# Between the layers of a graph-attention kernel: fused scale-and-add, row copies on ScalarE, waits by pairs, one carry round, no zero products

## What was changed

- After a layer's sums, one operation for each block of nodes scales and adds straight out of PSUM; before, one operation scaled all blocks and one for each batch added.
- ScalarE copies the new rows and attention terms out of PSUM, and the three score parts; VectorE did both. VectorE's leaky ReLU writes in place, without the scratch in TB.
- The first two transfers of codes into TB are issued ahead of the store of the table.
- In the maximum by destination both directions are scanned first, each has its carry across the partitions in the same round, and an add-and-max with a mask computed once (reach) brings the carry in. Before, a scan, a carry, a scan, a multiplication, a scan, a carry and a scan followed each other.
- The ring's first group of each turn is released, staged and gathered two tiles at a time, and the last group of a layer is awaited two tiles at a time.
- The product with zeros after every second tile of the aggregation is left out, and four of the seven PSUM banks are cleared ahead of the wait for the weights.

The diff, cut to its core:

```diff
--- before.py
+++ after.py
...
@@ -570,14 +579,15 @@
             sp.dma_start(x_d, flat(X)).then_inc(x_saved, 16)
 
             for l in range(NL):
-                store_table(l, TA)
-
                 first = l * (SG + 2)
                 def lo_group(g, place):
                     sp.dma_start(lo_ring[place], lo_d[bass.ds(g * GT * 2 * P, GT * 2 * P)].partition_broadcast(P)).then_inc(lo_landed[place], 16)
-                sp.wait_ge(parts_ready, l + 1)
+                sp.wait_ge(tb_free, l + 1)
+                for g in range(LR // 2):
+                    lo_group(g, g)
+                store_table(l, TA)
                 sp.wait_ge(table_written, 16 * (1 + len(STORES) * (l + 1)))
-                for g in range(LR):
+                for g in range(LR // 2, LR):
                     lo_group(g, g)
                 with sp.Fori(0, SG // LR - 1) as i:
                     for u in range(LR):
@@ -672,11 +682,35 @@
                         act.wait_ge(mid_mm, (l - 2) * NT3 + q - 1)
                     elif q >= 2:
                         act.wait_ge(row_mm, l * NT3 + q - 1)
-                    nc.scalar.copy(xt_ring[:, t % 2, 0:n * P], ps[:, t % 2, 0:n * P]).then_inc(turned_copied, 1)
+                    nc.scalar.copy(xt_ring[:, q % 2, 0:n * P], ps[:, q % 2, 0:n * P]).then_inc(turned_copied, 1)
+                    if q:
+                        take_rows(l, q - 1)
+                take_rows(l, NT3 - 1)
+
+            def take_rows(l, q):
+
+                b, n = THREES[q]
+                act.wait_ge(row_mm, l * NT3 + q + 1)
+                prod = ps[:, 4 + q % 2, 0:n * (D + 2)].rearrange("p (j d) -> p j d", d=D + 2)
+                nc.scalar.copy(TA[:, b:b + n, :], prod[:, :, 0:D])
+                nc.scalar.copy(att_s[:, b:b + n, :], prod[:, :, D:D + 2])
+                act.drain().then_inc(row_read, 1)
+                if any(q1 == q + 1 for q0, q1 in STORES):
+                    act.sem_inc(table_rows, 1)
 
             def stage_group(k, i, u):
 
                 g = pass_base[k] + u
+                if u % RR == 0:
...
+                            act.wait_ge(part_done, i * PARTS + PARTS * (SPLITS * (k - 1) + u // RR - 1) + q + 1)
+                        nc.scalar.copy(idx_ring[:, ring_place(k, u), 2 * q:2 * q + 2],
+                                       t_src[:, bass.ds(i * (RR * GT) + (u * GT + 2 * q), 2)]).then_inc(
+                            idx_staged if q == GT // 2 - 1 else part_staged, 1)
+                    return
                 act.wait_ge(tiles_done, i * RR + (g + 1))
                 nc.scalar.copy(idx_ring[:, ring_place(k, u), :],
                                t_src[:, bass.ds(i * (RR * GT) + u * GT, GT)]).then_inc(idx_staged, 1)
@@ -735,7 +769,11 @@
                 copy_turned_layer(l)
                 for u in range(RR):
                     stage_group(1 + l, 0, u)
-                act.wait_ge(parts_ready, l + 1)
+                act.wait_ge(hd_out, 2 * l + 2)
+                for part in range(3):
+                    nc.scalar.copy(hd_tiles[:, part, :].rearrange("p (c t) -> p c t", c=2),
+                                   ps[:, 2 * part:2 * part + 2, 0:NT_A // 2])
+                act.drain()
                 with act.Fori(0, SG // 2) as i:
                     for h in range(2):
                         act.wait_ge(score_mm, i * 2 + (l * SG + h + 1))
...
@@ -785,12 +825,22 @@
                     pool.reg_add(group, group, 1)
 
 
-                    pool.wait_ge(table_written, 16 * (1 + len(STORES) * k))
-                    pool.wait_ge(idx_staged, group)
+                    by_twos = k > 0 and u % RR == 0
+                    if not by_twos:
+                        pool.wait_ge(table_written, 16 * (1 + len(STORES) * k))
+                        pool.wait_ge(idx_staged, group)
                     for j in range(GT):
+                        if by_twos and j % 2 == 0 and j < GT - 2:
+                            pool.reg_add(part, part, 1)
+                            pool.wait_ge(table_written, 16 * (1 + len(STORES) * k))
+                            pool.wait_ge(part_staged, part)
+                        elif by_twos and j == GT - 2:
+                            pool.wait_ge(table_written, 16 * (1 + len(STORES) * k))
+                            pool.wait_ge(idx_staged, group)
                         pool.indirect_dma_start(
                             rows_in[place][:, j, :], None, tab,
-                            bass.IndirectOffsetOnAxis(ap=idx_ring[:, place, j:j + 1], axis=0)).then_inc(landed[place], 16)
+                            bass.IndirectOffsetOnAxis(ap=idx_ring[:, place, j:j + 1], axis=0)).then_inc(
+                                last_landed[j // 2] if k and u == SG - 1 else landed[place], 16)
                 if k == 0:
                     with pool.Fori(0, NTB // (RS * GT)) as i:
                         for u in range(RS):
@@ -895,12 +945,15 @@
                     mm = nc.tensor.transpose(psf[:, 2048 + c * P:2048 + (c + 1) * P], v[:, c * P:(c + 1) * P], ident[:])
                 mm.then_inc(layout_done, 1)
 
-            def carries(k):
-
-                pe.wait_ge(carry_in, 2 * k + 1)
-                nc.tensor.transpose(ps[0:1, 6, 0:P], carry_col[:], ident[:]).then_inc(carry_t, 1)
-                pe.wait_ge(carry_in, 2 * k + 2)
-                nc.tensor.transpose(ps[:, 7, 0:1], row_b[:], ident[0:1, 0:1]).then_inc(carry_t, 1)
+            def carries(l):
+
+                k = 2 + 4 * l
+                for q, (col, bank) in enumerate(((carry_col, 6), (carry_back, 7))):
+                    pe.wait_ge(carry_in, k + q + 1)
+                    nc.tensor.transpose(ps[0:1, bank, 0:P], col[:], ident[:]).then_inc(carry_t, 1)
+                for q, (row, bank) in enumerate(((row_b, 6), (row_c, 7))):
+                    pe.wait_ge(carry_in, k + q + 3)
+                    nc.tensor.transpose(ps[:, bank, 256:257], row[:], ident[0:1, 0:1]).then_inc(carry_t, 1)
 
             def dense(m, sources):
 
@@ -934,19 +987,21 @@
                 def turn_batch(q):
                     b, n = THREES[q]
                     t = layer_t[l] + q
-                    pe.wait_ge(dense_src, len(DENSE) * NBT + l * NT3 + q + 1)
+
+                    pe.wait_ge(dense_src, len(DENSE) * NBT + l * NT3 + min(q + 2 + q % 2, NT3))
                     pe.wait_ge(turned_copied, t - 1)
                     for j in range(n):
-                        mm = nc.tensor.transpose(ps[:, t % 2, j * P:(j + 1) * P], src[:, b + j, :], ident[:])
+                        mm = nc.tensor.transpose(ps[:, q % 2, j * P:(j + 1) * P], src[:, b + j, :], ident[:])
                     mm.then_inc(turned, 1)
 
                 def mid_batch(q):
                     n = THREES[q][1] * P
                     t, x = layer_t[l] + q, (l - 2) * NT3 + q
                     pe.wait_ge(turned_copied, t + 1)
+                    pe.wait_ge(dense_src, len(DENSE) * NBT + l * NT3 + min(q + 4 + q % 2, NT3))
                     if x >= 2:
                         pe.wait_ge(mid_done, x - 1)
-                    nc.tensor.matmul(ps[:, 2 + x % 2, 0:n], w_mid[:, l - 2], xt_ring[:, t % 2, 0:n],
+                    nc.tensor.matmul(ps[:, 2 + q % 2, 0:n], w_mid[:, l - 2], xt_ring[:, q % 2, 0:n],
                                      start=True, stop=True).then_inc(mid_mm, 1)
 
                 def rows_batch(q):
@@ -956,11 +1011,12 @@
                         pe.wait_ge(mid_done, (l - 2) * NT3 + q + 1)
                     else:
                         pe.wait_ge(turned_copied, t + 1)
+                    pe.wait_ge(dense_src, len(DENSE) * NBT + l * NT3 + min(q + 7 + q % 2, NT3))
                     if r >= 2:
                         pe.wait_ge(row_read, r - 1)
                     for j in range(n):
-                        left = src[:, b + j, :] if mixed else xt_ring[:, t % 2, j * P:(j + 1) * P]
-                        mm = nc.tensor.matmul(ps[:, 4 + r % 2, j * (D + 2):(j + 1) * (D + 2)], left, w_gat[:, l, :], start=True, stop=True)
+                        left = src[:, b + j, :] if mixed else xt_ring[:, q % 2, j * P:(j + 1) * P]
+                        mm = nc.tensor.matmul(ps[:, 4 + q % 2, j * (D + 2):(j + 1) * (D + 2)], left, w_gat[:, l, :], start=True, stop=True)
                     mm.then_inc(row_mm, 1)
 
                 turn_batch(0)
@@ -976,14 +1032,15 @@
                 if mixed:
                     rows_batch(NT3 - 1)
 
-            def clear(banks):
-                for q in range(banks):
+            def clear(banks, first=0):
+                for q in range(first, banks):
                     nc.tensor.matmul(ps[:, q, :], ones[:], zeros[:], start=True, stop=False, skip_group_check=True)
 
             def aggregate(k):
                 g0 = pass_base[k]
+                clear(4)
                 pe.wait_ge(pass_ready, k + 1)
-                clear(7)
+                clear(7, 4)
 
                 def multiply_group(i, u):
                     g = g0 + u
@@ -991,14 +1048,18 @@
```

(215 more changed lines are left out.)

## What the kernel has to compute

```python
h = x @ W
e = ea @ We
s = (h @ a_src)[src] + (h @ a_dst)[dst] + e @ a_edge
s = jax.nn.leaky_relu(s, NEG_SLOPE_ATT)
smax = jax.ops.segment_max(s, dst, num_segments=n)
ex = jnp.exp(s - jax.lax.stop_gradient(smax)[dst])
denom = jax.ops.segment_sum(ex, dst, num_segments=n)
alpha = ex / denom[dst]
out = jax.ops.segment_sum(h[src] * alpha[:, None], dst, num_segments=n)
return out + b
...
x0 = _gat_layer(...)
h = x0
for i in range(MID):
    c = _gat_layer(h, ...)
    beta = math.log(THETA / (i + 1) + 1.0)
    h = (1.0 - ALPHA) * c + ALPHA * x0
    h = (1.0 - beta) * h + beta * (h @ mid_ws[i])
    h = jax.nn.leaky_relu(h, 0.01)
return _gat_layer(h, ...)
```

## The kernel as it stood

| what | before |
|---|---|
| runs, median (lowest to highest) | 11362.99 us (11348.07 to 11363.22) |
| profiled execution, its own time | 11349.02 us |
| profiled execution, span | 11346.7 us |
| TensorE busy | 9080.2 us, 80% of the span |
| GpSimd busy | 7147.3 us, 63% |
| VectorE busy | 4988.8 us, 44% |
| ScalarE busy | 1095.7 us, 10% |
| gathers of the five layers: mean of one on GpSimd, by ring place | 962 to 968 ns |

### Profiler output for the unedited kernel

The page is one execution under the profiler, slowest core; times in us unless marked ns, Lnnn a source line. Parts: engine busy times, 40 slices in busy tenths (PEclk is TensorE's granted clock), DMA queues, the critical chain, the costliest instruction groups (busy, mean ns, idle before and its releaser), DMA issues.

```text
span 11346.7 us, 232087 instructions
## 1 busy us (share of the span) xinstructions
PE 9080.2 (80%) x70814; PEld 8257.9 (73%) x71171; DVE 4988.8 (44%) x15507; ACT 1095.7 (10%) x4203; POOL 7147.3 (63%) x7201
## 2 busy tenths in 40 slices
PE   6777777774888889986879977987799779876987
PEld 5555555554887778886879876976799669776976
DVE  8766666665444345213262226223622272227222
ACT  0011111110134550000000000000000000000000
POOL 0477777776777667300067766776677667766776
PEclk6555555556999999998855556555555565555555
DMA  1233333332234441554661126112611171117111
GB/s 65 57 73 70 70 71 72 73 70 63 88 127 139 161 147 51 186 212 167 245 207 54 54 87 215 53 53 68 226 54 54 51 243 54 54 50 244 54 53 54
DMA packets 517715, 1187.70 MB, mean 105 GB/s; under 512 B 166792, under 2 KB 290963, under 8 KB 499458
## 3 DMA queue, kind: packets, MB, share of 16 engines
q1 hardware_dynamic: 281942, 800.53, 21.7%
q0 software_dynamic: 230240, 370.38, 11.6%
q10 hardware_dynamic: 5056, 10.16, 0.3%
HBM read 1029.01 MB, written 151.53 MB: 104 GB/s over the span
## 4 chain that ended last, share of the span: by engine, by line
PE 34%; POOL 31%; issue 15%; DMA 11%; DVE 7%; DVEq 1%; ACT 1%; ACTq 0%; POOLq 0%; SPq 0%
PE ps L1000 9%; PE ps L1049 6%; POOL AGG L791 6%; POOL row_ring L791 5%; DMA TA<-lo_d 5%; DMA rec_dst<-rec_ring,pos_ring 4%; POOL rec_b L766 4%; PE ps L996 4%; POOL rec_dst L766 3%; POOL REC L791 3%; PE ps L999 3%; POOL X L791 3%; POOL H L791 3%; PE ps L1028 3%; PE ps L1026 2%
## 5 line engine op out<-in xcount | busy, mean ns | idle before, releaser
L996 PEld LDWEIGHTS ps<-ones_f,dw_ring 128*128 128x128 f32 x8320 | 2158.2, 317 | 534.6 <-issue 534.4
L1415 DVE TENSOR_SCALAR dw_ring<-col_f,t_lo,t_alpha 128x128 f32<-128x128 f32 x4160 | 1122.2, 357 | 3201.0 <-PE ps L1000 3198.6
L996 PE MATMUL ps<-ones_f,dw_ring 128*128 128x1 f32 x8320 | 1747.6, 279 | 459.2 <-issue 79.6
L766 POOL DMA_INDIRECT rec_b<-rec_ring,pos_ring x800 | 836.5, 1046 | 566.5 <-DVE pos_ring L1343 322.9
L791 POOL DMA_INDIRECT row_ring<-table,idx_ring x464 | 448.2, 966 | 1174.9 <-DMA table<-TA 982.4
L871 PE MATMUL ps<-row_ring,dw_ring 125*128 125x150 f32 x1600 | 681.9, 528 | 626.7 <-ACT bkt_seen L640 614.8
L766 POOL DMA_INDIRECT rec_dst<-rec_ring,pos_ring x800 | 854.4, 1068 | 301.3 <-issue 275.0
L999 PE MATMUL ps<-zeros,ones 128*128 128x512 bf16 x1735 | 980.9, 565 | 0.0
L1075 PE MATMUL ps<-hs_parts,dw_ring 128*128 128x25 bf16 x12480 | 695.8, 182 | 276.7 <-DVE dw_ring L1827 246.4
L791 POOL DMA_INDIRECT row_ring<-table_r,idx_ring x704 | 703.8, 1000 | 318.7 <-issue 206.6
L871 PEld LDWEIGHTS ps<-row_ring,dw_ring 125*128 125x128 f32 x1600 | 434.9, 333 | 643.0 <-ACT bkt_seen L640 630.9
(11 more groups left out here) (447 smaller groups left out, 19792.0 us busy)
## 6 DMA issues: line engine op xcount, KB each, us to landing
REC<-adj SPq DMA_DIRECT2D x125, 1600.0 KB, 6.2
TB<-lo_d SPq DMA_DIRECT2D x270, 512.0 KB
TA<-lo_d SPq DMA_DIRECT2D x260, 512.0 KB
adj<-REC SPq DMA_DIRECT2D x125, 960.0 KB
TA<-rows_f SPq DMA_DIRECT2D x200, 500.0 KB
TA<-rows_h SPq DMA_DIRECT2D x200, 250.0 KB
rec_b<-rec_ring,pos_ring POOLq DMA_INDIRECT x800
rec_dst<-rec_ring,pos_ring POOLq DMA_INDIRECT x800
```

What stands on the lines that cost most here:

```text
L766: pool.indirect_dma_start(rec, bass.IndirectOffsetOnAxis(ap=pos_ring[:, h, j, k:k + 1], axis=0), rec_ring[:, h, j, words], None).then_inc( ...
L996: nc.tensor.matmul(psf[:, bass.ds(blocks[j] + W_SUM, 1)], dw_ring[:, u % 2, j, :], ones_f[:, 0:1], start=False, stop=False, skip_group_che ...
L1415: last = V.tensor_scalar(dw_ring[:, u % 2, j, :], col_f[:, 0:P], t_lo[:, tl], t_alpha[:, tl], ALU.is_equal, ALU.mult)
```

## Expected

GpSimd's gathers were taken to pace the aggregation, leaving the serial path between layers to cut. Terms summed as 5 x 23 + 23 = 138 us, 133 counted, giving 11,230 us, range 11,180 to 11,290.

## Timing with the edit

Faster: a run takes 0.71% less time than it did.

The changed kernel takes 11274.96 us (median of three runs, 11273.17 to 11283.81) against 11362.99 us; the ratio is 0.9929 with a 95% interval of 0.9906 to 0.9951, so it is 88 us, or 0.7%, faster. The profiled executions give spans of 11282.0 and 11346.7 us.

What follows compares the result with a forecast made beforehand.

Steps and rivals of the forecast that it cites:

- row copies on ScalarE relieve VectorE: Between layers: with scaling and adding fused, saves 2 to 8 us, more in three mixed layers; some 23 us for all five.
- TensorE's half clock would set the pace: Between layers: caveat that TensorE at half clock may set the pace once VectorE is relieved; no size or chance given.
- the carries: Maximum by destination: one round drops a copy, a multiplication and two scans for two cheaper operations; 6 us a layer.
- the way to the first score: Start of score stage: score copies and first codes' 5.4 us flight leave the chain, only partly given back; 5.5 us a layer.
- the last group: End of aggregation: by pairs and without zeros, 8.5 us from landing to scaling becomes about 2; saves 6.5 a layer.
- Clears and release together: Start of aggregation: four of seven clears precede the wait and two tiles, not eight, free the ring; 5 us a layer.
- GpSimd's gathers set the pace: Aggregation: 688 gathers at about 1.25 us, 860 us, pace it, not busier TensorE; dropping zero products gains nothing in bulk.
- gathers would stretch: Aggregation: under denser work elsewhere, 60 ns on each of 3440 gathers, 206 us, giving 11,436 us; slower overall had chance 0.04.

## Looking back

### Why the prediction was right in direction and too large in size

The forecast was 11,230 us, from terms that add up to 138 us, of which 133 were counted without a reason for the 5; measured were 88 us, 85.1 in the layers of the profiled executions. The time fell inside the range, but one term had the wrong sign and one was left out.

**What shortened the kernel.** GpSimd issues 688 gathers a layer at 1.25 us each once the first place of its ring is free, and the layer ends when the last has been used. So whatever is cut from the serial path between the last gather of one layer and the first freed place of the next comes out at the end, within the 12.5 us by which the score stage alone differs among kernels that share its code (947.4 to 959.9 us). Four cuts do it, in sums over five layers: the single round of carries 30.8 us (19.8 to 13.5 us a layer), the last group awaited by pairs and without its zero products 26.2, the score parts on ScalarE with the codes issued early 25.5, the first release by pairs 23.6. With the waits by pairs undone alone, the layers took 39.2 us more and the kernel 11306.0 us; with the old carries put back alone, that stretch took its 19.8 us a layer again and the kernel 11288.3 us.

**The step that failed** is that row copies on ScalarE relieve VectorE and, with the fused scaling, save some 23 us. That stretch, from the last product of one layer to the score parts of the next, became 7.8 us longer over the four boundaries (117.2 to 125.0). The fused operation did its part: from the last product to the end of the scaling one mixed layer took 7.5 us (9001.87 to 9009.38) in place of 10.2. But ScalarE works its list in order, and the copy of the next turned batch stood behind a row copy that waited for TensorE, which itself waited for the turned batch. The Trainium skill, page "TensorE: Matmul & The Clock Gate", section "Architectural detail: the array is 16× 32×32, not 1× 128×128", says that ScalarE's queue is strictly first in, first out; the trace agrees, with 4.97 us of idle time ahead of a row copy while a turned batch lay ready. A batch took 2.85 us around that loop at a granted clock of 1.00, where VectorE had paced a batch in 2.07 us in the kernel before (its chain of waits, two row copies in turn):

```profile
9058.32 0.56 DVE TA L1745
...
9060.39 0.56 DVE TA L1745
```

With only the order of the two copies swapped, TensorE ran without gaps at 1.64 us a batch, the four boundaries took 98.6 us in place of 125.0 and 117.2 before, and the whole kernel 11240.9 us. So the 23 us were nearly there to be had (18.6), but most of them not from the move: with the row copies put back on VectorE alone the boundaries took 102.4 us. The worry that TensorE's half clock would set the pace was right in part: at 0.50 the loop took 4.21 us a batch, and the clock rose 16 to 20 us behind the last product at two boundaries. But at the boundary where it rose after 8.9 us, 33.0 us passed, and with the order swapped 26.6, though the clock rose only after 12.8 us.

**A term that was left out**: once the ring is released early, the stretch of gathers grew by 12.9 us. GpSimd is then through the first freed group before TensorE has used the second and waits 1.4 to 2.2 us in each layer, 7.0 us more in all than its usual gap of 0.30. With the pairs undone this wait is gone and the stretch 7.3 us shorter; the rest, 5.6 us, is of the size by which this stretch differs among kernels with the same code there (4320.5 to 4327.6 us).

**Terms near their size**: the carries, forecast 6 us a layer, gave 6.2; the way to the first score, forecast 5.5, gave 5.1; the last group, forecast 6.5, gave 5.2, since in the first and last layer TensorE was still at its products when the last rows landed (6.7 and 6.9 us from the last gather against 4.9 in the others). The 8.5 us from which that forecast started run from the landing to the last product; the scaling pass itself began after 9.5. Clears and release together, forecast 5, gave 4.8, all of it the release. The clears put ahead saved nothing (6.6 to 6.5 us a layer), as the first product waits for VectorE's weights, not for them; the timeline of TensorE after the change shows it:

```profile
9255.25 1.46 PE L1037 MATMUL ps<-zeros,ones 128*128 128x512 bf16 x3 [0.18 <-DVEq L1481]
9258.11 0.38 PE L1057 MATMUL ps<-ones_f,dw_ring 128*128 128x1 f32 x2 [1.40 <-DVE dw_ring L1474]
```

**Right**: that GpSimd's gathers set the pace, so that the zero products are worth nothing in the bulk. With them put back alone, TensorE was busy 9327.7 us in place of 8863.7 and the kernel's median moved by 2.4 us to 11277.3; at the two ends of the aggregations, where TensorE is waited for, it cost 9.7 us over the five layers. That gathers would stretch was the risk named; the mean of one, by ring place, was 961 to 972 ns after the change, against 962 to 968 before, so it did not come.

### What to carry to other kernels

When one engine paces a long stage without being the busiest, the other engines' work in that stage is hardly worth cutting (here 464 us more of TensorE's work moved the layers by 8.4); count instead the serial path from its last instruction of one stage to its first free one of the next, and cut there. When a copy is moved to another engine, write down that engine's list in order: a copy that waits for a product must not stand ahead of the copy which the product needs, or the idle engine becomes half of a loop. Finer waits paid here at the first and the last group of a stage, and a part was given back because the next whole group was late.

### What the runs showed of the hardware

In the kernel before, the first 87 us of one aggregation had a granted clock of 1.00, its full level of 2.4 GHz; in the changed kernel the same stretch has 0.51, with zero products put back 0.50. The window of the kernel before (columns as above):

```profile
9303.00:9390.00 87.00, 72.50 (x595) 68.39 (x606) 36.42 (x135) 3.16 (x16) 61.98 (x65) 1.00 0.18 50
```

The same view of the changed kernel, the same stretch:

```profile
9258.00:9345.00 87.00, 86.82 (x415) 86.54 (x415) 27.85 (x103) 2.94 (x15) 63.39 (x67) 0.51 0.20 50
```

TensorE is busy without a break in the second row and yet at 1.2 GHz. The Trainium skill, page "TensorE: Matmul & The Clock Gate", section "What's actually happening", has it that the slow state is the default and that activity releases it; these rows, 86.8 of 87 us busy at 0.51, do not bear that out. Before the change three of five layers had such a fast stretch. What decides it stays open: neither the zero products nor, put back alone, the old carries brought it back (0.50 in the same 87 us behind the first product there). It cost little: in the kernel before, the first place of the ring came free 5.4 to 6.2 us behind the first product with the fast start and 9.1 without it, and the gathers behind took 860.8 to 864.3 us and 861.9 to 864.5, since GpSimd paces the stage.
